# Ten-step attention phases per group, leading VectorE additions and offset reads of 13 in a one-core macaron layer

**Profile.** How to read it: one execution, slowest core, us unless ns; L and a number is a source line. 1 busy time by engine, 2 the same in 40 slices (tenths; PEclk the granted TensorE clock), 3 DMA queues, 4 the chain that set the end, 5 groups by cost and what they waited for, 6 DMA issues and landing times.

```text
span 603.4 us, 15012 instructions
## 1 busy us (share of the span) xinstructions
PE 471.9 (78%) x4256; PEld 427.0 (71%) x4256; DVE 333.6 (55%) x1467; ACT 298.8 (50%) x1042; POOL 280.3 (46%) x292
## 2 busy tenths in 40 slices
PE   3754999879797787888756687897777878999970
PEld 2543999779687676777644566787766777999960
DVE  4787344334445676665665736665645453555535
ACT  4542566546646545455322235555445346666640
POOL 1777777776412334443331232552344273555540
PEclk9999999999989999998975669998889898999995
DMA  8931532222411222210030311221111122344416
GB/s 249 331 92 61 144 85 82 76 75 59 116 50 32 59 60 67 64 39 24 17 88 19 87 54 51 67 60 42 47 43 44 33 88 65 95 122 118 114 39 209
DMA packets 54094, 49.27 MB, mean 82 GB/s; under 512 B 9207, under 2 KB 44288, under 8 KB 54016
## 3 DMA queue, kind: packets, MB, share of 16 engines
q1 hardware_dynamic: 44496, 30.83, 19.1%
q0 software_dynamic: 9088, 17.07, 8.5%
q10 hardware_dynamic: 432, 0.42, 0.3%
HBM read 26.97 MB, written 23.13 MB: 83 GB/s over the span
## 4 chain that ended last, share of the span: by engine, by line
PE 57%; DVE 14%; issue 11%; ACT 8%; DMA 5%; POOL 3%; DVEq 2%; SPq 0%; POOLq 0%; ACTq 0%
PE bank L1059 20%; PE bank L1069 18%; PE scores L1134 3%; PE bank L993 3%; PE bank L987 2%; PE scores L1151 2%; DVE x_rows L857 2%; ACT hidden_t L539 2%; DVE weights L867 2%; POOL slot_rows L444 2%; DMA pick_rows<-result,target_i 2%; DVE result L830 2%; PE bank L1050 2%; PE scores L1112 2%; DVE w_now L813 1%
## 5 line engine op out<-in xcount | busy, mean ns | idle before, releaser
L456 POOL DMA_INDIRECT pick_rows<-result,target_i x156 | 154.4, 990 | 219.1 <-DVE result L830 164.6
L539 ACT ACTIVATE hidden_t<-bank,w_now 128x128 f32<-128x128 f32 x624 | 177.9, 369 | 122.1 <-PE bank L1059 120.6
L1069 PE MATMUL bank<-w,hidden_t 128*128 x1248 | 169.6, 280 | 11.1 <-DVE result L830 7.8
L1059 PE MATMUL bank<-got_t,w_now 128*128 128x128 f32 x1248 | 176.9, 287 | 0.8 <-DVE w_now L813 0.5
L1059 PEld LDWEIGHTS bank<-got_t,w_now 128*128 128x128 f32 x1248 | 159.8, 200 | 8.9 <-issue 7.9
L1069 PEld LDWEIGHTS bank<-w,hidden_t 128*128 128x128 f32 x1248 | 154.9, 195 | 14.7 <-issue 14.6
L444 POOL DMA_INDIRECT slot_rows<-sent,place_i x128 | 124.3, 971 | 83.3 <-DVE place_i L708 46.6
L830 DVE TENSOR_TENSOR result<-bank,bias 128x128 f32<-128x128 f32 x156 | 45.4, 291 | 128.0 <-PE bank L1069 127.3
L813 DVE COPY w_now<-w 128x516 f32 x156 | 68.2, 440 | 29.6 <-issue 27.9
L532 ACT ACTIVATE got_t<-bank 128x128 f32<-128x128 f32 x156 | 45.6, 292 | 21.0 <-PE bank L1050 20.7
L867 DVE TENSOR_TENSOR weights<-scores,score_decay 128x1024 f32<-128x1024 f32 x32 | 38.8, 1219 | 22.9 <-PE scores L1134 22.9
(11 more groups left out here) (97 smaller groups left out, 462.9 us busy)
## 6 DMA issues: line engine op xcount, KB each, us to landing
got<-slot_rows SPq DMA_DIRECT2D x156, 66.0 KB, 1.9
back<-pick_rows SPq DMA_DIRECT2D x24, 256.0 KB, 3.0
pick_rows<-result,target_i POOLq DMA_INDIRECT x156, 2.4
slot_rows<-zero_rows SPq DMA_DIRECT2D x32, 66.0 KB, 2.2
w<-in_W1b SPq DMA_DIRECT2D x8, 258.0 KB
w<-in_W SPq DMA_DIRECT2D x8, 256.0 KB
slot_rows<-sent,place_i POOLq DMA_INDIRECT x128
out_rows<-x_rows SPq DMA_DIRECT2D x8, 256.0 KB
```

What stands on the lines that cost most here:

```text
L456: nc.gpsimd.indirect_dma_start(out=pick_rows[j // STAGE_TILES % GROUPS], out_offset=bass.IndirectOffsetOnAxis(ap=target_i[:, u:u + 1].bitc ...
L539: last = nc.scalar.activation(hidden_t[:, j % 2, c * TILE:(c + 1) * TILE], ps_hidden_t[j % 2][:, c * TILE:(c + 1) * TILE], ACT.Relu, bias= ...
L1059: last = nc.tensor.matmul(ps_hidden_t[j % 2][:, c * TILE:(c + 1) * TILE], w1_now[:, j % W1_RING, c * TILE:(c + 1) * TILE], got_t[:, j % 2, :],
L1069: last = nc.tensor.matmul(ps_result[j % 2], hidden_t[:, j % 2, c * TILE:(c + 1) * TILE], w2[:, bass.ds(at + c * D, D)], start=c == 0, stop ...
```

**Old kernel.**

| measure | value |
|---|---|
| median of 3 runs | 606.79 us (604.11 to 607.03) |
| profiled execution | 605.07 us, span 603.4 us |
| PE busy | 471.9 us (78%), mean granted clock 0.931 |
| DVE busy | 333.6 us (55%) |
| ACT busy | 298.8 us (50%) |
| POOL busy | 280.3 us (46%) |
| chain that ended last | PE 57%, DVE 14%, issue 11%, ACT 8%, DMA 5% |

**Computes.**

```python
def _ffn(x):                       # 8 experts, top 2, D=128, FF=512
    logits = x @ router_w + router_b
    topk_scores, topk_idx = jax.lax.top_k(logits, 2)
    gates = jax.nn.softmax(topk_scores, axis=-1)
    combine = einsum('bsk,bske->bse', gates, one_hot(topk_idx, 8))
    return sum_e combine[..., e] * (relu(x @ W1[e] + b1[e]) @ W2[e] + b2[e])

def _attn(x):                      # 8 heads of 16, retention with decay gamma[h]
    q, k, v = heads(x @ Wq), heads(x @ Wk), heads(x @ Wv)
    o[i] = sum_{j<=i} scale * gamma[h]**(i-j) * (q[i] . k[j]) * v[j]
    return merge(o) @ Wo

x = x + 0.5 * _ffn(_layernorm(x))
x = x + _attn(_layernorm(x))
x = x + 0.5 * _ffn(_layernorm(x))
```

**Patch.** The one sequence of 18 steps becomes two phases of ten steps, one for each group: a step that prepares the first pair, eight attention steps, and a step that finishes the routing of the last pair. Phase 0 holds all 39 units of stage 1 and phase 1 all 39 of stage 2: 8 units in the first step of phase 0, 3 in each attention step and 7 in its last; in phase 1 it is 5, then 3 (one step has 4), then 9. There are four slots in place of five. No step of the middle is without units, and no pair of group 1 is prepared in a step of group 0. On VectorE the addition of the expert results to the next pair, and its layer-norm statistics, move from behind the second slot to the front of the step; ScalarE's normalisation and TensorE's transposes of that pair move from behind the third slot to ahead of it. The offsets that TensorE, VectorE and SyncE read into registers are read 13 at a time in place of 4. ScalarE, GpSimd and TensorE follow the same order of steps; of their edits only TensorE's is shown.

```diff
+LOADED_AT_ONCE = 13
...
-SLOTS = 5
+SLOTS = 4
+STEPS = [(g, l) for g in range(GROUPS) for l in range(-1, GROUP_PAIRS + 1)]
 UNITS_PER_SLOT = {
-    -1: (3, 3, 1, 0, 0),
-    0: (1, 2, 1, 1, 0), 1: (1, 2, 1, 1, 0), 2: (1, 2, 1, 1, 0), 3: (1, 1, 1, 1, 0),
-    4: (1, 1, 1, 1, 0), 5: (1, 2, 1, 1, 0), 6: (1, 1, 1, 1, 0),
-    7: (0, 0, 0, 0, 0), 8: (0, 0, 0, 0, 0), 9: (0, 0, 0, 0, 0),
-    10: (1, 2, 1, 1, 0), 11: (1, 2, 1, 1, 0), 12: (1, 2, 1, 1, 0), 13: (1, 2, 1, 1, 0),
-    14: (1, 1, 1, 1, 0), 15: (1, 1, 1, 1, 0), 16: (2, 1, 1, 0, 7),
+    (0, -1): (2, 2, 2, 2), (0, GROUP_PAIRS): (1, 1, 1, 4),
+    (1, -1): (1, 2, 1, 1), (1, GROUP_PAIRS): (1, 1, 1, 6),
 }
 UNITS, UNITS_DONE = {}, {}
 _j = STAGE_TILES
-for _s, _counts in UNITS_PER_SLOT.items():
-    for _slot, _count in enumerate(_counts):
-        UNITS[_s, _slot] = range(_j, _j + _count)
+for _g, _l in STEPS:
+    _even = (1, 1, 1, 0) if _g == 0 else (1, 1, 1, _l % 8 in (3, ))
+    for _slot, _count in enumerate(UNITS_PER_SLOT.get((_g, _l), _even)):
+        UNITS[_g, _l, _slot] = range(_j, _j + _count)
         _j += _count
-        UNITS_DONE[_s, _slot] = _j - 1
-assert _j == 3 * STAGE_TILES
+        UNITS_DONE[_g, _l, _slot] = _j - 1
+    assert _l < GROUP_PAIRS or _j == (_g + 2) * STAGE_TILES, _j
...
-            count = min(4, STAGE_TILES - j % STAGE_TILES)
+            count = min(LOADED_AT_ONCE, STAGE_TILES - j % STAGE_TILES)
...
-            def middle(s):
-                if s == -1:
-                    await_results(0)
-                    load_back(0)
-                    load_back(1)
-                elif s == GROUP_PAIRS - 1:
+            def middle(g, l):
+                b = g * GROUP_PAIRS + l
+                if 0 <= l < GROUP_PAIRS - 2:
+                    load_back(b + 2)
+                for slot in range(SLOTS):
+                    for j in UNITS[g, l, slot]:
+                        load_ahead(j)
+                    if (g, l, slot) == (0, -1, 0):
+                        await_results(0)
+                        load_back(0)
+                        load_back(1)
+                if (g, l) == (0, GROUP_PAIRS):
+                    clear_ends(2)
+                    start_run(2)
                     await_results(1)
                     load_back(GROUP_PAIRS)
                     load_back(GROUP_PAIRS + 1)
-                elif s + 2 < GROUP_PAIRS or GROUP_PAIRS <= s < PAIRS - 2:
-                    load_back(s + 2)
-                for slot in range(SLOTS):
-                    if (s, slot) in ((GROUP_PAIRS + 1, 0), (PAIRS, SLOTS - 1)):
-                        clear_ends(2 if slot == 0 else 3)
-                    if (s, slot) == (GROUP_PAIRS + 1, SLOTS - 1):
-                        start_run(2)
-                    for j in UNITS[s, slot]:
-                        load_ahead(j)
...
-            for s in range(-1, PAIRS + 1):
-                middle(s)
+            for g, l in STEPS:
+                middle(g, l)
+            clear_ends(3)
...
-            def middle(s):
-                here, before, after = 0 <= s < PAIRS, 0 <= s - 1 < PAIRS, 0 <= s + 1 < PAIRS
-                if here:
-                    copy_keys_values(s)
-                for j in UNITS[s, 0]:
+            def take_norm(b):
+                wait_for(dve, added, b, PAIR)
+                take_stats(att, b, 0)
+                take_moments(att, b, 0)
+                invert_variance(att, b, 0)
+
+            def middle(g, l):
+                b = g * GROUP_PAIRS + l
+                here, before, after = 0 <= l < GROUP_PAIRS, l > 0, l + 1 < GROUP_PAIRS
+                if here and after:
+                    add_pick(0, b + 1, back_landed(b + 1))
+                if here:
+                    copy_keys_values(b)
+                if here and after:
+                    add_pick(1, b + 1, None)
+                for j in UNITS[g, l, 0]:
                     unit(j)
                 if here:
-                    decay_queries(s)
-                    mask_state(s)
-                    weigh_scores(s, 0)
-                for j in UNITS[s, 1][:1]:
+                    decay_queries(b)
+                    mask_state(b)
+                if here and after:
+                    take_norm(b + 1)
+                if here:
+                    weigh_scores(b, 0)
+                if here and after:
+                    scale_mean(att, b + 1, 0)
+                for j in UNITS[g, l, 1][:1]:
                     unit(j)
                 if here:
-                    weigh_scores(s, 1)
-                for j in UNITS[s, 1][1:]:
+                    weigh_scores(b, 1)
+                for j in UNITS[g, l, 1][1:]:
                     unit(j)
-                if after:
-                    add_pick(0, s + 1, back_landed(s + 1))
-                    add_pick(1, s + 1, None)
-                    wait_for(dve, added, s + 1, PAIR)
-                    take_stats(att, s + 1, 0)
-                    take_moments(att, s + 1, 0)
-                    invert_variance(att, s + 1, 0)
-                for j in UNITS[s, 2]:
+                if not here and after:
+                    add_pick(0, b + 1, back_landed(b + 1))
+                    add_pick(1, b + 1, None)
+                    take_norm(b + 1)
+                    scale_mean(att, b + 1, 0)
+                if before:
+                    add_router_bias(1, b - 1)
+                    take_top(1, b - 1)
+                    take_index(1, b - 1)
+                    mark_picks(1, b - 1)
+                    count_picks(1, b - 1)
+                for j in UNITS[g, l, 2]:
                     unit(j)
-                if after:
-                    scale_mean(att, s + 1, 0)
-                if here:
-                    add_projection(s)
-                    wait_for(dve, att["x_ready"], s)
-                    take_stats(prep[1], s, 1)
-                    take_moments(prep[1], s, 1)
-                    invert_variance(prep[1], s, 1)
+                if here:
+                    add_projection(b)
+                    wait_for(dve, att["x_ready"], b)
+                    take_stats(prep[1], b, 1)
+                    take_moments(prep[1], b, 1)
+                    invert_variance(prep[1], b, 1)
                 if before:
-                    add_router_bias(1, s - 1)
-                    take_top(1, s - 1)
-                    take_index(1, s - 1)
-                    mark_picks(1, s - 1)
-                    count_picks(1, s - 1)
-                for j in UNITS[s, 3]:
-                    unit(j)
-                if here:
-                    scale_mean(prep[1], s, 1)
-                if before:
-                    weigh_ranks(1, s - 1)
-                    take_places(1, s - 1)
-                if s == GROUP_PAIRS:
-                    list_tiles(2)
-                if s == PAIRS:
-                    list_tiles(3)
-                for j in UNITS[s, 4]:
+                    weigh_ranks(1, b - 1)
+                    take_places(1, b - 1)
+                if l == GROUP_PAIRS:
+                    list_tiles(2 + g)
+                if here:
+                    scale_mean(prep[1], b, 1)
+                for j in UNITS[g, l, 3]:
...
-            def middle(s):
-                here, before, after = 0 <= s < PAIRS, 0 <= s - 1 < PAIRS, 0 <= s + 1 < PAIRS
-                if here:
-                    project(s)
-                units(s, 0, (prep[1]["ranked_ready"], s - 2), (att["norm_t_ready"], min(s, PAIRS - 1)))
-                if here:
-                    make_state(s)
+            def middle(g, l):
+                b, step = g * GROUP_PAIRS + l, (g, l)
+                here, before, after = 0 <= l < GROUP_PAIRS, l > 0, l + 1 < GROUP_PAIRS
+                ranked_before = b - 2 if before else g * GROUP_PAIRS - 1
+                normed = min(b, (g + 1) * GROUP_PAIRS - 1)
+                normed_next = min(b + 1, (g + 1) * GROUP_PAIRS - 1)
+                if here:
+                    project(b)
+                units(step, 0, (route[2]["chain"], 0) if step == (1, -1) else (prep[1]["ranked_ready"], ranked_before),
+                      (att["norm_t_ready"], normed))
+                if here:
+                    make_state(b)
                 if before:
-                    await_transpose_bank(s, 0)
-                    wait_for(pe, att["norm_t_ready"], min(s, PAIRS - 1))
-                    transpose_norm(prep[1], s - 1, ps_norm_t)
-                if here:
-                    score(s)
-                units(s, 1, None, (prep[1]["norm_t_ready"], s - 1))
-                if here:
-                    mix_values(s)
-                units(s, 2)
-                if here:
-                    project_out(s)
+                    await_transpose_bank(step, 0)
+                    wait_for(pe, att["norm_t_ready"], normed)
+                    transpose_norm(prep[1], b - 1, ps_norm_t)
+                if here:
+                    score(b)
+                units(step, 1, None, (prep[1]["norm_t_ready"], b - 1) if before else None)
```

(95 more changed lines are left out.)

**After the run.** The edit cost 2.0% of the run time.

The changed kernel took 618.77 us (median of 4 runs, 613.03 to 620.82), beside 605.58 us for the kernel before (four runs; the table before has the first three): 1.0203 times the time before, with a 95% interval of 1.0126 to 1.0279. It is slower, where 578 us had been forecast; whether by more than 2% the interval leaves open. The profiled execution took 613.03 us with a span of 611.2 us, and was the quickest of the four.

A forecast was written before the change was run, and what follows sets the result against it. TensorE bounds the ends; in the middle, steps with units keep it busy, those without run at the attention chain's latency. 607 - 26 - 8 - 3 + 5 + 6, about 581, taken as 578 us; range 560 to 597.

The forecast's parts named there:

- offsets read 13 at a time: On TensorE's queue, 12 offset reads in place of 40 at 1.0 us each, most hidden behind products: 3 us gained.
- The even spread: From 310 to 360 us, steps almost without units: spreading the units evenly was to gain about 26 us.
- the lead: VectorE's additions and statistics at the step's front: half of TensorE's 25.3 us wait for normed rows gone, 8 us taken.
- the thinner steps: Three units in place of four or five leave waits less filled: 0.3 us for each of 16 steps, 5 us lost.
- The last 3 us of the forecast: Outside the stretches counted, evenly filled steps were to keep the clock up: from about 581 to 578 us.
- The turn between the groups: At the two phase starts, three or four units stand before transposes needing results from DRAM: 3 us lost each.
- the rival named beside the forecast: Three units don't cover the chain: 16 steps some 3 us longer, 48 us, about 620 us; chance of slower 0.09.

**Why the prediction was wrong.**

**The main cause: offsets read 13 at a time.** The prediction took 12 reads in place of 40 for a gain of 3 us, as if a read cost the same whatever it brings. Here a read grew with its values: a median of 1.0 us for 4 and 3.1 us for 13, some 0.24 us each. TensorE's 40 reads summed to 34.1 us, its 12 long ones to 32.5 us. In stages 0 and 3, where units (blocks of 128 rows, each through its expert) run alone, what matters is the length of one read beside the slack of the pipeline: in stage 3 VectorE is idle for up to 1.14 us of the 1.9 us that a unit takes, reads of 1.0 us left the pace as it was (72.3 us for 38 units), and one of 3.1 us stopped TensorE for 1.94 us and left it at half clock for the next 16 products (82.1 us for 38 units). Lengths between the two weren't tried. With the reads put back to 4 and nothing else, the changed kernel took 597.49 us, 1.2% less than the kernel before; with reads of 13 and nothing else, the kernel before took 619.82 us, 2.6% more. The sign of this term was wrong, and it alone turns a gain of 6 us into a loss of 13 us. The Trainium skill bears on it: its page "Runtime: NRT & Kernel Launch", section "Instruction fetch mechanics", gives about 200 ns for each register of a TENSOR_LOAD even in bulk. The Trainium skill tells this of loads from HBM, and here the values come from a tile on the chip. By its figure 13 values are an estimated 2.6 us. The trace has 2.7 to 3.6 us for nine of the twelve reads on each engine, near that but above it, and only 1.0 to 1.4 us for the other three; what sets these apart stands in the last section.

**The even spread: near the size forecast, but with the lead in it.** The prediction set a gain of 26 us for putting units into the steps that had none. Length less busy time times granted clock gives what a stretch loses. The lines of the kernel before, of the changed kernel with reads of 4, and of that kernel with the additions, norm and transposes of the next pair put back later in the step (the lead undone; its first and third stretch) follow. The stretches run from VectorE's copy of the keys of pair 0 to that of pair 7, to that of pair 8, to that of pair 15 (start and end, length, busy us of PE, PEld, DVE, ACT, POOL, granted clock, DMA share, GB/s).

```profile
169.00:302.00 133.00, 107.76 (x1124) 96.11 (x1122) 83.32 (x333) 67.04 (x234) 50.86 (x52) 0.99 0.16 46
302.00:318.00 16.00, 9.79 (x89) 7.22 (x87) 9.06 (x36) 5.06 (x16) 5.74 (x6) 0.72 0.30 87
318.00:460.00 142.00, 110.95 (x1027) 95.61 (x1027) 85.02 (x343) 61.70 (x211) 49.16 (x51) 0.84 0.18 51
```

```profile
169.00:282.00 113.00, 90.45 (x948) 77.31 (x948) 74.01 (x300) 54.03 (x185) 40.81 (x42) 0.97 0.17 49
282.00:342.00 60.00, 44.30 (x357) 40.67 (x357) 26.21 (x111) 26.27 (x93) 25.90 (x26) 0.89 0.23 66
342.00:459.00 117.00, 94.33 (x971) 81.32 (x971) 75.43 (x307) 56.19 (x192) 42.28 (x44) 0.96 0.17 48
```

```profile
170.00:296.00 126.00, 91.31 (x945) 79.26 (x945) 75.29 (x304) 54.65 (x187) 41.41 (x44) 0.96 0.16 44
...
354.00:480.00 126.00, 91.55 (x965) 79.87 (x964) 76.67 (x308) 56.03 (x193) 43.25 (x45) 0.97 0.16 45
```

In the third stretch the kernel before loses 142 - 110.95 x 0.84 = 49 us, the changed one 117 - 94.33 x 0.96 = 26 us: 23 us gained, by the even spread, the lead and the thinner steps together. With the lead undone the same stretch loses 126 - 91.55 x 0.97 = 37 us, so about half of the gain needs the lead. The last 3 us of the forecast, for a better clock elsewhere, didn't come: the clock of the first stretch was 0.99 before and 0.97 after.

**The turn between the groups: mis-sized.** The prediction put each of the two phase starts at 3 us. The second stretch above is the turn from group 0 to group 1: it loses 60 - 44.30 x 0.89 = 21 us, where the kernel before lost 16 - 9.79 x 0.72 = 9 us there. So the turn costs 12 us. In the changed kernel with reads of 4 the chain of waits through it is (start us, us, what):

```profile
317.46 1.15 PE bank L1081 x8
318.61 2.22 issue
320.83 0.32 PE bank L1062
...
330.88 0.53 DVE x_rows L861 x2
331.42 0.03 issue
331.44 0.62 DVE x_rows L861 x2
...
333.75 0.38 issue
334.13 0.49 ACT norm L504
334.61 0.14 issue
334.75 0.41 PE bank L999 x2
```

TensorE waits once for the first blocks of stage 2 (2.22 us and a slow pair of transposes behind it; the profile calls it issue, but SyncE gathers the first of these blocks only from 318.31 us on), and then 4.51 us, from the end of the third unit, until pair 8 has been added to and normed. The results of the last unit of stage 1 and the first of stage 2 are 7.7 us apart, those of its third and fourth 8.2 us, where 1.9 us is the pace: 12 us in these two places. The first start didn't grow: from the last result of stage 0 to the key copy of pair 0 the changed kernel with reads of 4 loses 6 us of 23.3 us, and the kernel before 6 us of 21.6 us.

**The lead: larger, spent, and not by the wait that was named.** The prediction set a gain of 8 us for putting VectorE's additions and statistics ahead in the step, since half of TensorE's 25.3 us of waiting at the next pair's transposes should go, and 5 us lost to steps with fewer units (0.3 us a step). That wait didn't go: TensorE idles 28.2 us ahead of these transposes in the changed kernel and 26.8 us with reads of 4, now mostly for ScalarE's copy of the expert block ahead of them. Yet in steps of three units the lead is worth 27.9 us: with reads of 4 the kernel took 597.49 us with it and 625.38 us without. In the profiles seven steps of the first group take 113 us with it and 126 us without, and the wait of TensorE that shrinks most with it is that for VectorE's weighed scores, from 33.1 to 9.9 us. The thinner steps cost more than forecast: in the first group, whose steps lost units (4.6 a step before, 3 after), the first stretch loses 133 - 107.76 x 0.99 = 26 us before, 126 - 91.31 x 0.96 = 38 us with the lead undone and 113 - 90.45 x 0.97 = 25 us with the lead. That is 1.7 us a step in place of 0.3 (in an order of work that leaves most of these transposes without a unit behind them, as the old table gave them one), and the lead did no more than pay for it. So the rival named beside the forecast, that three units don't cover the chain of waits, holds in part for the kernel without the lead. (Its price was mis-added: 48 us on top of 578 are 626 us, not 620.) Whether transposes placed elsewhere would win back the new wait for ScalarE's copy wasn't tried.

The sum as measured, against the kernel before: 23 us from the second group's steps, about 1 us from the first group's, 12 us given back at the turn, leaves some 12 us by this account of the profiles, where 26 us were forecast without the better clock; the two profiled spans differ by 3.6 us and the medians by 6.3 us, so an account by mean clocks is good to some microseconds only. Then the long reads add 21 us by the medians, in place of taking 3 us off.

**What to carry to other kernels.**

A read of values into an engine's registers is engine time that grew with the values here: don't take fewer reads for a gain before you know what one longer read costs. Batch it no larger than the idle time that the engine has in one round of the pipeline (1.0 us fitted into 1.14 us, 3.1 us did not), and split it rather than gather it when the engine feeds another. When units are spread evenly over a latency-bound chain, look at what they leave uncovered: here a step with fewer units showed its chain (1.7 us a step), and the turn, with three units between the last result of one stage and the transposes that needed it back from DRAM, left TensorE idle for 4.51 us. A wait that is removed in front of an instruction can come back as a wait for the bank that it writes: add up the idle time ahead of the instruction, whatever ended it.

**What the runs showed of the hardware.**

One gap of 1.94 us in TensorE's work was followed by 16 products at half the granted clock (1.95 and 1.92 us for eight, against 1.06 us), so this stall of 1.94 us cost 3.7 us. In stage 3 of the changed kernel the mean clock was 0.96, where the kernel before had 1.00.

Whether a read of offsets is quick went with where it starts. A table of them has one value for each of the 156 units, and each stage of 39 begins its reads anew. Reads of four that start at a multiple of four, which are those of stage 0, took 0.30 to 0.61 us; all other reads of four took 0.86 to 1.46 us. (The last read of a stage brings three values; it took 0.66 to 1.12 us, in stage 0 too.) Of the reads of 13 only those at units 0, 52 and 104 start at a multiple of four; these took 1.0 to 1.4 us, the others 2.7 to 3.7 us. This held without exception on TensorE, VectorE and SyncE in the traces of all six kernels. VectorE's reads of four in the kernel before, the nine of stage 0 (start at 0 to 32) and nine of stage 1 (39 to 71), and its reads of 13 at units 52 and 65 of the changed kernel (ns min/median/max, first and last start us):

```profile
L293 DVEq TENSOR_LOAD <-expert_offset x9: 343/382/609, 57.7 to 128.1; - x9
L293 DVEq TENSOR_LOAD <-expert_offset x9: 960/966/1145, 144.1 to 261.3; - x9
...
L292 DVEq TENSOR_LOAD <-expert_offset x1: 1098/1098/1098, 186.0 to 186.0; - x1
L292 DVEq TENSOR_LOAD <-expert_offset x1: 3175/3175/3175, 251.5 to 251.5; - x1
```

So 0.24 us a value is the price of a read that starts elsewhere. No run moved the start of a stage in the table, so that stages which begin at a multiple of four would make reads of 13 harmless isn't shown.
